# A graph attention kernel: the first table's stores move from SyncE's queue to ScalarE's

**Profiler page.** One profiled execution on the slowest core, in us unless ns is written; L12 is line 12 of the kernel. 1 busy time (PEld: TensorE's weight loads), 2 busy tenths in 40 slices (PEclk: granted clock), 3 DMA queues, 4 the chain that ended last, 5 costly groups with the idle time before them and its releaser, 6 DMA issues.

```text
span 6584.7 us, 114777 instructions
## 1 busy us (share of the span) xinstructions
PE 4323.0 (66%) x26255; PEld 3329.1 (51%) x26255; DVE 4213.2 (64%) x11349; ACT 3527.8 (54%) x9392; POOL 4736.0 (72%) x4997
## 2 busy tenths in 40 slices
PE   4677667666776777775665656666656666656665
PEld 4555555555555555554454544444445445445444
DVE  5777777777777777773566335655655655655647
ACT  2455555545555555554565246656656556556655
POOL 2777777777777777777775477777777777777773
PEclk6555555556555555555576555765765765765766
DMA  3222222222222222223231232232232232232222
GB/s 99 62 59 60 58 58 59 59 58 58 61 58 58 58 60 58 58 59 64 50 63 47 54 63 51 63 67 50 62 68 50 61 68 50 63 68 50 62 48 89
DMA packets 347004, 397.26 MB, mean 60 GB/s; under 512 B 194214, under 2 KB 256339, under 8 KB 345464
## 3 DMA queue, kind: packets, MB, share of 16 engines
q0 software_dynamic: 156000, 247.42, 20.0%
q1 hardware_dynamic: 190496, 144.47, 7.8%
HBM read 330.66 MB, written 62.43 MB: 60 GB/s over the span
## 4 chain that ended last, share of the span: by engine, by line
POOL 70%; issue 23%; DVE 3%; PE 3%; SPq 1%; DMA 1%; POOLq 0%; ACT 0%; DVEq 0%; ACTq 0%
POOL big L742 69%; PE bank L1091 1%; DVE big L1824 1%; DVE z_col L1817 1%; PE bank L1340 0%; PE bank L1156 0%; DVE big L1842 0%; SPq L478 0%; DMA table<-room 0%; DVE big L1958 0%; DVE big L1963 0%; SPq L491 0%; PE bank L1214 0%; DMA arena<-table 0%; DVE z_col L1816 0%
## 5 line engine op out<-in xcount | busy, mean ns | idle before, releaser
L742 POOL DMA_INDIRECT big<-table,c_idx x4875 | 4609.8, 946 | 1670.5 <-issue 1485.1
L848 ACT ACTIVATE side<-bank 64x512 bf16<-64x512 f32 (+1 forms) x1365 | 736.2, 539 | 1732.7 <-PE bank L1121 1597.3
L1156 PE MATMUL bank<-room,big 128*98 128x64 f32 x9750 | 1582.7, 337 | 1.1
L1156 PEld LDWEIGHTS bank<-room,big 128*98 128x98 f32 x9750 | 1484.2, 250 | 16.8
L836 ACT ACTIVATE big<-big,c_w 128x97 f32<-128x97 f32 x4875 | 1392.3, 364 | 0.1
L1121 PE MATMUL bank<-ident,room 128*64 128x128 f32 x4875 | 1198.0, 389 | 141.1 <-ACT side L848 76.0
L1527 DVE TENSOR_TENSOR arena<-bank,arena 125x500 f32 x979 | 663.4, 678 | 370.1 <-PE bank L1182 96.7
L1121 PEld LDWEIGHTS bank<-ident,room 128*64 128x64 f32 x4875 | 690.9, 158 | 335.1 <-issue 188.2
L1182 PE MATMUL bank<-arena 128*125 128x250 bf16 x1958 | 556.3, 402 | 432.6 <-DVE arena L1527 296.5
L1241 PE MATMUL bank<-ident,c_v 128*25 128x128 f32 x195 | 79.8, 409 | 1021.0 <-DVE c_v L1652 1021.0
L1650 DVE TENSOR_REDUCE c_own<-bank 128x50 f32<-128x150 f32 x195 | 61.1, 313 | 917.2 <-DMA big<-table,c_idx 887.2
(11 more groups left out here) (261 smaller groups left out, 5476.5 us busy)
## 6 DMA issues: line engine op xcount, KB each, us to landing
big<-table,c_idx POOLq DMA_INDIRECT x4875
counts_d<-arena SPq DMA_DIRECT2D x89, 488.3 KB
big<-table SPq DMA_DIRECT2D x150, 193.4 KB
arena<-counts_d SPq DMA_DIRECT2D x6, 3125.0 KB
a_win<-table SPq DMA_DIRECT2D x975, 0.5 KB
table<-room SPq DMA_DIRECT2D x50, 193.4 KB
arena<-table SPq DMA_DIRECT2D x50, 193.4 KB
t_int<-dst_pad SPq DMA_DIRECT2D x576, 12.5 KB
```

Of the source, the lines that this page charges most:

```text
L742: pool.indirect_dma_start(rows[:, r, t, :], None, table, bass.IndirectOffsetOnAxis(ap=c_idx[:, r, t:t + 1], axis=0)).then_inc(ring["gather ...
L848: act.activation(onehot_t[0:W, k % TURN_BUFS, 0:n * P], psX[0:W, 0:n * P], ACT.Copy).then_inc(s["onehot_copied"], 1)
L1156: last = pe.matmul(bank_sum[PAIR[r]][0:SUMS, k * W:(k + 1) * W], rows[:, r, t, 0:SUMS], onehot[:, r, t, :], start=(t % GT == 0), stop=(t % ...
```

**Old kernel.**

| what | before |
|---|---|
| time, median of 3 runs | 6588.2 us (6586.61 to 6591.1) |
| the profiled execution | 6586.46 us, span 6584.7 us |
| chain that ended last | POOL 70%, issue 23%, DVE 3%, PE 3% |
| POOL gathers, L742 | x4875, 4609.8 us busy, 946 ns each |
| stores of a table window, `table<-room` | x50, 193.4 KB each |
| issue of one table store on SyncE, up to 250 us | 262 / 263 / 7669 ns (lowest, median, highest) |
| busy share of the 16 DMA engines, 16 to 32 us and 48 to 73 us | 0.33 and 0.38 |
| ScalarE's two copies of a window (L1033, L811), from 73 us | 0.58 and 0.49 us |
| begin of one window to the next, 73 to 120 us | 2.2 to 2.6 us |
| VectorE begins the check of the targets (L1912) | 114.35 us |
| SyncE's issue of the tiles' first and last targets (L496, L497) | 8.19 and 6.75 us |

**Computes.**

```python
h = jnp.maximum(_layernorm(x, axis=-1), 0.0)          # x: [12500, 96]

def _gat_conv(x, src, dst, W, a_src, a_dst, b, n_nodes):
    h = x @ W.T
    alpha_s = h @ a_src
    alpha_d = h @ a_dst
    e = _leaky(alpha_s[src] + alpha_d[dst], NEG_SLOPE_ATT)
    m = jax.ops.segment_max(e, dst, num_segments=n_nodes)
    ex = jnp.exp(e - m[dst])
    z = jax.ops.segment_sum(ex, dst, num_segments=n_nodes)
    msg = h[src] * (ex / z[dst])[:, None]
    return jax.ops.segment_sum(msg, dst, num_segments=n_nodes) + b

residual = h
h = _leaky(_graph_norm(_gat_conv(h, ..., W1, ...), ...), 0.01)
h = _graph_norm(_gat_conv(h, ..., W2, ...), ...)
out = x + _leaky(h + residual, 0.01)
```

**Patch.** SyncE no longer issues the first layer's table stores; after its input loads it goes on to its wait for the flag. ScalarE issues them on its own queue: in turn w it copies window w - 2 out of PSUM and, behind that copy, waits until it has completed and issues that window's store. The second layer's stores stay with SyncE. (`of_window(table, w)` is the window's 500 rows, `step` moves an index by some turns.)

```diff
--- before.py
+++ after.py
@@ -677,7 +677,6 @@
                     for k in range(len(x_loads)):
                         load_x(k, x_homes[k])
 
-            store_windows(0)
             sp.wait_ge(s["flag_ready"], 1)
             unordered = sp.value_load(flag[0:1, 0:1], min_val=0, max_val=1)
 
@@ -809,6 +808,14 @@
                 act.wait_ge(s["projected"], l * NW + w + 1)
                 last_rows(act, "table_written", l, i, r)
                 act.activation(tabs[0:BLOCK, r, :, :], bank_rows[r][0:BLOCK, 0:BPW * ROW].rearrange("p (b c) -> p b c", b=BPW), ACT.Copy).then_inc(s["tab_copied"], 1)
+
+            def store_table(i, r):
+
+                if not exists(NW, i, r):
+                    return
+                w = i * RING + r
+                act.wait_ge(s["tab_copied"], w + 1)
+                act.dma_start(of_window(table, w), tabs[0:BLOCK, r, :, :]).then_inc(ring["table_written"][r], 16)
 
             def last_rows(eng, name, l, i, r):
                 pi, pr = step(i, r, -RING)
@@ -1036,6 +1043,8 @@
             def make_table(l):
                 for w in range(NW):
                     first_turn(l, w // RING, w % RING)
+                    if l == 0:
+                        store_table(*step(w // RING, w % RING, -COPY_LAG))
                     k = w // X_LOAD + 1
                     if l == 0 and k < len(x_loads):
                         if w % X_LOAD == 2:
@@ -1044,6 +1053,8 @@
                             deviation(k)
                 for w in range(max(NW - COPY_LAG, 0), NW):
                     copy_table(l, w // RING, w % RING)
+                    if l == 0:
+                        store_table(w // RING, w % RING)
 
             make_table(0)
             act.wait_ge(s["flag_ready"], 1)
```

**Estimate beforehand.** GpSimd's gathers set the end over the whole span; the prologue before them was bound by ScalarE's 31.8 us wait for the first store. Sum: 6588.2 - 31.8 + 2 = 6558.4, taken as 6559 us, range 6553 to 6573.

**Outcome.** Change in run time: -0.37%.

The changed kernel takes 6565.6 us (median of 6 runs, 6562.36 to 6568.07) beside 6590.5 us before: 24.9 us less, a ratio of 0.9963 with a 95% interval of 0.9953 to 0.9973. Its profiled span is 6562.8 us, 21.9 us shorter.

A forecast was written before the change was run, and what follows sets the result against it.

The forecast's parts named there:

- The stall of the ring: First table's prologue: ScalarE waits 31.8 us for the first window's store; leaving at about 31 us would remove this wait.
- Everything behind the stall moves with it: After the stall: the order check's end (121.4), firsts' spread (120.4) and first gather (132.0) shift along with the 31.8 us.
- ScalarE's own cost: ScalarE's store issues and short waits for its own copies: mostly hidden, except near the squares, 1 to 2 us in all.
- Room on the DMA engines: In the prologue the 16 DMA engines are busy only 33 to 38%, so a second queue should find room.
- The check load stays in time: Ahead of the order check: load in by 72.7 us, wanted at about 82.6, in time even if stores slow it.
- The way to the other side: Shared descriptor work holds ScalarE's issues up to 8.2 us each; stall stays, loads delayed: 6592 us; slower given 0.02.
- stores that land late: Stores landing late among SyncE's small-element loads could stall the ring for some us; allowed for in the range.
- the 2 us in the sum: Term added to the forecast time for ScalarE's store issues and short copy waits, put at 1 to 2 us.

**Why the prediction was right, and the step in it that failed.**

- **The stall of the ring, right.** The prediction said that the first table is held by ScalarE's wait of 31.8 us for the first store, which SyncE can issue only at 57.4 us behind its loads. (The copies of table windows stand in four slots until they are stored.) In the changed kernel the first store leaves at 30.7 us, window 4 is copied at 40.9 us (forecast 40.9, before 72.7), and the time falls by 24.9 us. With ScalarE's queue kept but the first four stores held until the check load had landed, the wait was back (33.9 us) and the kernel took 6604.1 us beside 6602.4 us before. **The main cause of the gain is that the first stores leave 27 us earlier (30.7 us instead of 57.4); the second queue as such gives nothing that these runs can show.**
- **Everything behind the stall moves with it, right in kind.** First gather to end, the gain passes nearly unchanged: the first gather comes 20.2 us sooner, the last projections of the second table 19.5 us (3682.99 to 3663.51 us), the profiled span ends 21.9 us sooner. (Before, TensorE's spread of the first targets began at 120.4 us, where the prediction has it, and ended at 122.9; it was thus the later of the two things ahead of the flag, behind the check's last pass at 121.4.)
- **ScalarE's own cost, small, as forecast.** An issue took 0.27 us (first 0.57) and most windows still follow each other in 2.2 to 2.6 us. The 1 to 2 us of the forecast were not measured alone.
- **Room on the DMA engines, wrong.** The prediction read the busy share of 0.33 to 0.38 as room for a second queue. It is the mark of transfers that use about a third of the engines, and those were full. In the changed kernel the share is again 0.33 to 0.36, at 109 to 124 GB/s. From 34 to 41 us SyncE's queue moved 0.83 MB before, and 0.46 MB in the changed kernel beside 0.41 MB of stores. The trace has the start and the length of each packet: in the changed kernel from 41 to 49 us never fewer than five were under way at once, and exactly five for 73% of the time; before, from 59 to 65 us, with only the check load (the targets of all edges, for the check of their order) on the move, it was five for 97%. With the check load's 125 rows issued as 112 and 13, the same bytes went at up to 399 GB/s with the share at 0.9 or more, and from 77 to 82 us sixteen packets were under way for 58% of the time; with the stores so split, SyncE's untouched single-element load fell from 15.7 to 9.6 us of issue.
- **The check load stays in time, wrong, by the same step.** The forecast had it wanted at 82.6 us and there in time even if the stores slowed it. It was wanted at 86.7 to 88.0 us in the runs that did not wait for it, and came at 96.3. It delayed the check by 9.6 us and, on the way, a store of the ring, so that ScalarE waited 7.9 us. Without the load the first gather came at 103.4 us, with it split at 103.6, in the changed kernel at 111.8: a loss of 8.2 to 8.4 us. That is the difference between the forecast shift of 29.8 us (31.8 less 2) and the 20.2 us of the trace, but for 1.2 to 1.4 us. A likely place for these, not tested: behind the stall the windows came closer together. From the copy of window 4 to that of window 24 the kernel before took 47.2 us, the one without the check load 51.1. In times, splitting the load, the stores, or both gave 29.6, 29.5 and 29.9 us; the changed kernel gave 24.9 and, in a second set of runs, 21.3. Only the kernel with both splits ran beside the changed one (6559.8 against 6568.5 us, 8.6 us less, with no overlap of the runs); for either split alone the times don't settle it, and the first gather in the traces does.
- **The way to the other side.** It had SyncE's loads holding ScalarE's issues for as long as they last. ScalarE's issues never took over 0.57 us. What was slowed was the other queue: SyncE's, by the stores.

The time of 6565.6 us lies within the range of 6553 to 6573, which had room for "stores that land late". The loss was larger than the 2 us in the sum, and the step behind most of it was one that the prediction had ruled out: a load that comes too late. That it was small enough for the range is in part luck.

The Trainium skill has both halves of the failed step. Its page DMA: Bandwidth & Descriptors, section Issuing engines are not separate DMA queues, says that DMAs of all issuing engines "will ultimately run on the same 16 DMA engines and interleave with each other"; the traces agree (15.7 us of issue on SyncE with whole stores beside it, 8.2 without). The same page, section Why a DMA increments its semaphore by 16 and not by 1, says that a transfer takes the largest number of engines up to 16 that divides the slowest dimension, sizes of 1 aside, of both its sides. As an estimate from that page, 125 rows give 5 engines, a share of 0.31, and 112 and 13 rows give 16 and 13. The measured shares of 0.33 and over 0.9 are near that, and so are the five and sixteen packets under way at once. No view here names the engines one by one.

**What to carry to other kernels.**

When a ring of buffers waits for stores, look at what the issuing engine has to issue first: the first store's time is what counts, and here another queue helped only by that. Before giving work to a second queue, ask whether a low DMA share with a flat rate is room or a few full engines; if transfers have 125 rows, issuing them as 112 and 13 is a cheap test, and here it turned about 120 into up to 399 GB/s. And list what the moved transfers will now run beside: a load that was early on an idle path can become the last thing waited for.

**What the runs showed of the hardware that was not expected.**

- For transfers of 125 rows, about 120 GB/s at a share of 0.33 of 16 engines with one queue, and 109 to 124 GB/s at 0.33 to 0.36 with two; 222 GB/s at a share of 0.80 from 73 to 82 us, and up to 399 at 0.9 or more, when the check load was issued as 112 and 13 rows.
- Two queues with such transfers shared the rate about evenly: 0.50 and 0.50 MB from 41 to 49 us of the changed kernel.
- The single-element loads held a larger share and moved next to nothing: 14 GB/s at a share of 0.52 from 48 to 56 us of the kernel before. The load of 979 elements took 8.2 us to issue behind a load of x, 15.7 us when whole stores ran beside that and 9.6 us when split ones did.
- A store of 193 KB issued at 76.8 us, beside the check load of 1562.5 KB on the other queue, let its ring slot free only at 94.3 us, 17.5 us later.
